# Stage 1 of a GroupNorm, convolution and 2-D LSTM kernel: group means three groups ahead, and the largest weight found by TensorE and VectorE

**Profiler page.** One profiled execution on the slowest core, in us unless ns is written; L12 is line 12 of the kernel. 1 busy time (PEld: TensorE's weight loads), 2 busy tenths in 40 slices (PEclk: granted clock), 3 DMA queues, 4 the chain that ended last, 5 costly groups with the idle time before them and its releaser, 6 DMA issues.

```text
span 2279.3 us, 52220 instructions
## 1 busy us (share of the span) xinstructions
PE 1853.6 (81%) x20315; PEld 1357.7 (60%) x20315; DVE 1913.7 (84%) x5255; ACT 1062.7 (47%) x2249; POOL 599.6 (26%) x954
## 2 busy tenths in 40 slices
PE   6998859996555544789998888999898888899876
PEld 3443324442111112678987787877788777799875
DVE  4879757886878877788889999999999999988886
ACT  2755636676000001555554555544454555555554
POOL 3434323342111111222223222122222222222221
PEclk9999979998877776799999999999999999999995
DMA  7666555662798893333242222221222222221221
GB/s 301 253 232 253 217 198 208 248 237 92 261 350 302 306 350 64 30 46 59 49 75 55 57 61 66 66 68 28 67 63 59 58 54 53 47 63 41 45 31 12
DMA packets 331270, 292.10 MB, mean 128 GB/s; under 512 B 267280, under 2 KB 304400, under 8 KB 325392
## 3 DMA queue, kind: packets, MB, share of 16 engines
q1 hardware_dynamic: 329296, 263.62, 38.3%
q10 hardware_dynamic: 1728, 25.17, 2.6%
HBM read 187.63 MB, written 92.28 MB: 123 GB/s over the span
## 4 chain that ended last, share of the span: by engine, by line
DVE 47%; ACT 7%; PE 3%; issue 3%; DMA 0%; POOL 0%; SPq 0%; POOLq 0%; ACTq 0%
DVE h_split L1056 9%; DVE kept L1015 7%; DVE cell L1033 7%; DVE h L1043 7%; ACT tanh_c L992 7%; DVE h_split L1047 6%; DVE kept_sum L1020 5%; DVE new L1026 5%; PE gates_ps L922 3%; DVE hsum L1066 3%; ACT gates L984 1%; PE gates_ps L929 0%; DMA x<-skewed_last 0%; SPq L870 0%; POOL xhat L900 0%
## 5 line engine op out<-in xcount | busy, mean ns | idle before, releaser
L922 PE MATMUL gates_ps<-h_split,gate_w_split 128*128 128x28 f16 (+46 forms) x7422 | 455.3, 210 | 108.5 <-DVE h_split L1047 102.9
L922 PE MATMUL gates_ps<-x_split,gate_w_split 128*128 128x26 f16 (+48 forms) x7350 | 533.7, 224 | 2.1 <-DVE x_split L999 2.1
L912 POOL TENSOR_TENSOR x<-x,h 128x36 f32<-128x36 f32 (+31 forms) x490 | 238.9, 488 | 1020.2 <-DVE h L1043 1020.2
L236 PE MATMUL conv_ps<-x_in,toep 128*128 128x512 f32 x1024 | 468.1, 612 | 21.8 <-POOL x_in L211 21.8
L922 PEld LDWEIGHTS gates_ps<-x_split,gate_w_split 128*128 128x128 f16 x7350 | 464.5, 99 | 10.4 <-DVE x_split L999 2.2
L922 PEld LDWEIGHTS gates_ps<-h_split,gate_w_split 128*128 128x128 f16 x7422 | 368.3, 98 | 155.8 <-DVE h_split L1047 132.8
L992 ACT ACTIVATE tanh_c<-cell 128x36 f32<-128x36 f32 (+31 forms) x490 | 155.0, 316 | 621.3 <-DVE cell L1033 619.0
L984 ACT ACTIVATE gates<-gates_ps,ps_scale 128x144 f32<-128x144 f32 (+31 forms) x490 | 338.8, 691 | 41.2 <-PE gates_ps L922 39.8
L236 PEld LDWEIGHTS conv_ps<-x_in,toep 128*128 128x128 f32 x1024 | 194.0, 194 | 248.0 <-issue 225.6
L922 PE MATMUL gates_ps<-hsum,gate_w_split 128*128 128x154 f16 (+60 forms) x2169 | 224.4, 249 | 64.6 <-DVE hsum L1066 64.3
L571 PE MATMUL y_ps<-h_in,w_plain 128*128 128x512 f32 x256 | 167.8, 765 | 129.0 <-POOL h_in L600 58.9
(11 more groups left out here) (100 smaller groups left out, 1967.9 us busy)
## 6 DMA issues: line engine op xcount, KB each, us to landing
x_in<-x_tiles SPq DMA_DIRECT2D x32, 2312.0 KB, 8.8
conv_scratch<-soft SPq DMA_DIRECT2D x32, 1024.0 KB, 6.0
h_in<-conv_scratch SPq DMA_DIRECT2D x64, 512.0 KB, 3.7
xr_in<-x_res SPq DMA_DIRECT2D x64, 512.0 KB, 4.4
toep<-toeplitz SPq DMA_DIRECT2D x32, 512.0 KB, 9.9
x_scratch<-skewed ACTq DMA_DIRECT2D x8, 2048.0 KB, 17.3
x_scratch<-skewed_last ACTq DMA_DIRECT2D x4, 2048.0 KB, 18.0
x<-x_scratch SPq DMA_DIRECT2D x3, 512.0 KB, 6.0
```

The costliest lines, as they stand in the source:

```text
L236: mm = pe.matmul(conv_ps[m % CONV_RING][:, bb * TILES:(bb + 2) * TILES], toep[g % SLOTS][:, c, right, :], rhs, start=(right == 0), stop=(r ...
L912: pool.tensor_tensor(x, x, h[d % 2][:, b0:b1, 1 + i0:1 + i0 + n], ALU.add).then_inc(out_added, 1)
L922: return pe.matmul(gate_ps[g], w_split[:, w_half, part, GATES.index(g), :], rhs, start=start, stop=stop, skip_group_check=True)
```

**Old kernel.**

- median of 3 runs: 2285.28 us (2283.82 to 2285.35)
- the profiled execution's own time: 2281.12 us
- its span in the trace: 2279.3 us
- mean granted TensorE clock: 0.923
- TensorE busy, whole span: 1853.6 us (81%)
- VectorE busy: 1913.7 us (84%)
- GpSimd busy: 599.6 us (26%)
- TensorE busy in 300 to 350 us: 26.41 us of 50, granted clock 0.76
- TensorE busy in 350 to 400 us: 47.93 us of 50, granted clock 1.00
- TensorE busy in 120 to 230 us (groups with corner taps): 99.80 us of 110, granted clock 0.96

**Task.**

```python
# x: (4, 128, 128, 128) f32, NHWC
def _gn(v, G=32, eps=1e-5):                       # 32 groups of 4 channels
    g = v.reshape(B_, H_, W_, G, C_ // G)
    m = mean(g, axis=(1, 2, 4)); s = var(g, axis=(1, 2, 4))
    return ((g - m) / sqrt(s + eps)).reshape(v.shape)

# layer 0, on n = _gn(x): 7x7 circular depthwise convolutions
b_t = conv(n, B_kernel) * sigmoid(conv(n, gate_B_kernel))
a_t = A_kernel_spatial * sigmoid(conv(n, gate_A_kernel))
... log-space scan of 8 steps over softplus(a_t), softplus(b_t) ...
x = x + h_final @ W_out + b_out
# layer 1, on _gn(x): 2-D LSTM over the 128 x 128 cells, 5 gates, weights (128, 128) each
x = x + lstm2d(_gn(x), wf0, uf0, bf0, ..., bc)
```

**Change tried.** The partial means and their matmul run three groups ahead (`MEAN_AHEAD = 3`), the squares and the variance stay two ahead. In TensorE's order the square sum now stands after channel 2 and the mean sum after channel 3; in VectorE's order the squares stand before the product of channel 1 and the means behind `extra`. `mv` has two buffers. The largest weight over the partitions is found without GpSimd: VectorE scales an identity matrix (a new 64 KB input) by each partition's maximum, TensorE spreads that diagonal with the matrix of ones, and VectorE takes the maximum of the row.

```diff
+MEAN_AHEAD = 3
@@ stage1, sync
             sp.dma_start(keep["bias"][:], lstm_b).then_inc(w_loaded, 16)
+            sp.dma_start(eye[:], identity).then_inc(w_loaded, 16)
@@ stage1, gpsimd
                 op.then_inc(normed, 1)
-                if g == W_MAX_GROUP:
-                    hold(pool, w_part_max, 1, held)
-                    pool.partition_all_reduce(w_max[:, 1:2], w_max[:, 0:1], P, bass.bass_isa.ReduceOp.max
-                                              ).then_inc(w_all_max, 1)
@@ stage1, tensor
+            def spread_weight_max():
+                pe.wait_ge(w_part_max, 1)
+                pe.matmul(wmax_ps, all_ones[:], max_diag[:], start=True, stop=True).then_inc(w_all_max, 1)
+
             pe.wait_ge(ones_set, 1)
-            for g in range(STAT_AHEAD):
+            for g in range(MEAN_AHEAD):
                 sum_of_means(g)
-                sum_of_squares(g)
+                if g < STAT_AHEAD:
+                    sum_of_squares(g)
             for g in range(G):
                 pe.wait_ge(normed, g + 1)
...
                 channel(g, 2)
                 if g + STAT_AHEAD < G:
-                    sum_of_means(g + STAT_AHEAD)
+                    sum_of_squares(g + STAT_AHEAD)
                 channel(g, 3)
-                if g + STAT_AHEAD < G:
-                    sum_of_squares(g + STAT_AHEAD)
+                if g == W_MAX_GROUP + 1:
+                    spread_weight_max()
+                if g + MEAN_AHEAD < G:
+                    sum_of_means(g + MEAN_AHEAD)
@@ stage1, vector
             def largest_weights():
-                dve.wait_ge(w_loaded, 48)
+                dve.wait_ge(w_loaded, 64)
                 chain(dve.tensor_scalar(w_abs[:].bitcast(I32), w[:].bitcast(I32), 0x7FFFFFFF, None, ALU.bitwise_and))
-                dve.tensor_reduce(w_max[:, 0:1], w_abs[:], mybir.AxisListType.X, ALU.max).then_inc(w_part_max, 1)
+                chain(dve.tensor_reduce(w_max[:, 0:1], w_abs[:], mybir.AxisListType.X, ALU.max))
+                dve.tensor_scalar(max_diag[:], eye[:], w_max[:, 0:1], None, ALU.mult).then_inc(w_part_max, 1)
@@
             def weight_scale():
                 dve.wait_ge(w_all_max, 1)
-
+                chain(dve.tensor_reduce(w_max[:, 1:2], wmax_ps, mybir.AxisListType.X, ALU.max))
@@
-            for g in range(STAT_AHEAD):
+            for g in range(MEAN_AHEAD):
                 part_means(g)
-                part_squares(g)
-                variance(g)
+                if g < STAT_AHEAD:
+                    part_squares(g)
+                    variance(g)
             for g in range(G):
                 multiply(g, 0)
                 if g + STAT_AHEAD < G:
-                    part_means(g + STAT_AHEAD)
+                    part_squares(g + STAT_AHEAD)
                 multiply(g, 1)
                 extra(g)
-                if g + STAT_AHEAD < G:
-                    part_squares(g + STAT_AHEAD)
+                if g + MEAN_AHEAD < G:
+                    part_means(g + MEAN_AHEAD)
                 multiply(g, 2)
```

More of the change, by code:

```diff
@@ L88, in kept_buffers, with stage1 @@
     }
-def stage1(nc, keep, x_tiles, toeplitz, corner_x, corner_kernels, lstm_w, lstm_b, lstm_b_row, conv_out, stats_out):
+def stage1(nc, keep, x_tiles, toeplitz, corner_x, corner_kernels, identity, lstm_w, lstm_b, lstm_b_row, conv_out, stats_out):
     with ExitStack() as ctx:
@@ L109, in stage1 @@
         bn = sb("bn", [P, B, 6])
-        mv = sb("mv", [P, B, 2])
+        mv = [sb(f"mv{s}", [P, B, 2]) for s in range(2)]
         dev = sb("dev", [P, B])
@@ L119, in stage1 @@
         w_max = sb("w_max", [P, 4])
+        eye = sb("eye", [P, P])
+        max_diag = sb("max_diag", [P, P])
         w_scale = sb("w_scale", [P, 1])
@@ L127, in stage1 @@
         ssq_ps = ctx.enter_context(nc.psum_tensor("ssq_ps", [P, 512], F32))
+        wmax_ps = mean_ps[:, 2 * P:3 * P]
         x_loaded = [sem(f"x_loaded{s}") for s in range(SLOTS)]
@@ L222, in sum_of_means @@
                 pe.wait_ge(part_mean, g + 1)
-                pe.matmul(mean_ps[:, 0:B], all_ones[:], mv[:, :, 0], start=True, stop=True).then_inc(sum_mean, 1)
+                pe.matmul(mean_ps[:, 0:B], all_ones[:], mv[g % 2][:, :, 0], start=True, stop=True).then_inc(sum_mean, 1)
             def sum_of_squares(g):
@@ L293, in part_means @@
                 for b in range(B):
-                    op = dve.bn_aggr(mv[:, b, :], bn[:, b, :])
+                    op = dve.bn_aggr(mv[g % 2][:, b, :], bn[:, b, :])
                 op.then_inc(part_mean, 1)
@@ L305, in part_squares @@
                 dve.wait_ge(dev_step, 3 * g + 1)
-                dve.tensor_tensor(dev[:], mv[:, :, 0], shift_scale[s][:, 0, :], ALU.add).then_inc(dev_step, 1)
+                dve.tensor_tensor(dev[:], mv[g % 2][:, :, 0], shift_scale[s][:, 0, :], ALU.add).then_inc(dev_step, 1)
                 dve.wait_ge(dev_step, 3 * g + 2)
@@ L309, in part_squares @@
                 dve.wait_ge(dev_step, 3 * g + 3)
-                dve.tensor_tensor(ssq[:], dev[:], mv[:, :, 1], ALU.add).then_inc(part_ssq, 1)
+                dve.tensor_tensor(ssq[:], dev[:], mv[g % 2][:, :, 1], ALU.add).then_inc(part_ssq, 1)
             def variance(g):
@@ L1090, in _, with build @@
                         kept_parts(k + 1)
-def build(nc, out, x_tiles, toeplitz, x_res, corner_x, corner_kernels, w_out, b_out, group_mean, lstm_w, lstm_b, lstm_b_row):
+def build(nc, out, x_tiles, toeplitz, x_res, corner_x, corner_kernels, w_out, b_out, group_mean, identity, lstm_w, lstm_b, lstm_b_row):
     conv = nc.dram_tensor("conv_scratch", (G * 2, P, B * TILES), F32, kind="Internal").ap()
@@ L1100, in build @@
         kept = kept_buffers(nc, ctx)
-        stage1(nc, kept, x_tiles, toeplitz, corner_x, corner_kernels, lstm_w, lstm_b, lstm_b_row, conv, stats)
+        stage1(nc, kept, x_tiles, toeplitz, corner_x, corner_kernels, identity, lstm_w, lstm_b, lstm_b_row, conv, stats)
         x2_last = ctx.enter_context(nc.sbuf_tensor("skewed_last", [P, S_LEN], F32))
@@ L1183 @@
         "group_mean": np.kron(np.eye(G, dtype=np.float32), np.full((GC, GC), 1.0 / GC, np.float32)),
+        "identity": np.eye(C, dtype=np.float32),
         "lstm_w": np.stack([np.stack([a[c1 + k + g] for g in GATES], 1) for k in "wu"], 1).reshape(C, -1),
```

**Forecast.** The prediction took TensorE to set the pace in stage 1, with gains there reaching the end. Its terms, -23.7 - 6 - 4 + 5.5 + 0.7 = -27.5 us, gave 2257.8 us; it predicted 2258 us, range 2250 to 2268.

**Effect.** Run time went up by 1.4%.

The change makes the kernel slower: 2315.22 us (2311.65 to 2316.87) against 2284.55 us before, a ratio of 1.0138 with a 95% interval of 1.0116 to 1.016. The profiled execution's span went from 2279.3 to 2315.1 us. The granted TensorE clock over the span went from 0.923 to 0.918.

A forecast was written before the change was run, and what follows sets the result against it.

The forecast's parts named there:

- The hole at group 18: Stage 1: TensorE idles 21.81 us because GpSimd, stuck around the all-reduce, normalises group 18 late; removing the all-reduce gives -23.7 us.
- The later start: Kernel start: TensorE needs group 2's means before its first convolution, which moves from 21.78 to near 27 us; +5.5 us.
- the same sum in another order: Seven tap groups: VectorE's work from first product to last statistic is only reordered, TensorE stands about as long; no change expected.
- The small waits outside the taps: TensorE's waits for VectorE's statistics: about six mean waits go, -6 us, and some 4 us of square waits in groups 17 to 23.
- The late loads: Smaller risk: the load for the means of g + 3 lands after 11.6 us at worst, exceeding the channels' 14.2 us now and then.
- The way to a slower kernel: GpSimd's stall stays, start costs 5.5 us, late loads hold TensorE about 1 us in most groups: 2291 us; slower overall: 0.02.

**Why the prediction was wrong.**

**The hole at group 18 (forecast -23.7 us): right.** With the largest weight found by VectorE and TensorE alone, the kernel before fell by 25.2 us to 2257.6 us.

**The later start (forecast +5.5 us): right.** The first convolution moved from 21.78 to 27.19 us, +5.4 us.

**The step that failed: in the groups with corner taps VectorE's work was taken to be "the same sum in another order", with nothing lost, and in the others small waits were only to fall away.** Both were worked out with the durations that the operations had in their old places. The means three groups ahead cost 57.6 us in all, and 52 us beside the start. Between the normalisations of groups 3 and 17, which takes in all seven tap groups, the changed kernel needs 259.2 us where the kernel before with the all-reduce taken away alone needs 230.9 us; from group 17 to 31 it needs 245.5 instead of 216.4 us. Three things made this up:

1. The squares moved in front of the second product, where GpSimd normalises. There their operations with two SBUF operands were held: the last took 0.96 us in the mean instead of 0.16, the first 0.67 instead of 0.47. The 0.47 was a sign: in 11 of its 32 groups the kernel before had this operation at 1.06 us. With those operands in PSUM, alone, the changed kernel fell by 27.8 us to 2287.4 us.
2. In the same place the squares rewrite a buffer whose last content is still being stored. The store is that of the statistics four groups earlier. In the old place it had always landed, so no row of the trace before showed this wait; in the new place it is 27.2 us, 19.2 of them after 300 us, and 2.9 us in a late group. With eight buffers instead of four, alone, the kernel fell by 26.7 us to 2288.5 us. Both together gave 31.9 us and not the sum, since either alone brings the squares nearly in time.
3. In the tap groups the means stand behind the taps, where the squares stood before, and the taps moved forward in their place. TensorE stood 3.4 us for statistics in such a group, in two pieces; now it stands 5.5 us, 4.5 of them in one piece at the group's end. With causes 1 and 2 taken away it is still 5.1 us in one piece, and the taps, now beside GpSimd, take 5.69 instead of 4.21 us. With the means in front of the taps in seven groups, alone, the changed kernel fell by 33.0 us to 2282.2 us; on top of the other two edits this was worth 48.2 us and gave 2235.2 us. That is more than the 28.3 us lost between groups 3 and 17, since it also takes away the waits that the kernel before had in tap groups.

**Main cause.** The new order of VectorE's work makes the statistics late, through operations that GpSimd now holds and through a wait for a store: the two edits against these gave 31.9 of the 57.6 us back. Against the kernel before with the all-reduce taken away alone, TensorE waited 34.7 us more for them, and its convolutions were busy 23.0 us longer for the same matmuls, at a granted clock of 0.90 instead of 0.95 between 120 and 290 us. These 57.7 us, read from two traces, stand against the 25.2 us that the all-reduce gave back. A wait that ends the group costs more than its own length: behind 4.5 to 5.1 us of standing the clock was at the lower level for part of the next matmuls (24 took 13.2 to 13.4 us where they take 10.56 us at full clock). The forecast's sum left the clock out in these groups altogether.

**The small waits outside the taps (forecast -10 us): wrong.** The last four groups took 16.0 to 18.1 us instead of 14.2 and 15.5 us by turns, and groups 17 to 31 together lost 29.1 us. With eight buffers and the deviation in PSUM the last groups took 14.2 to 14.5 us, as the forecast had them, but the whole stretch was still 4.6 us longer than with the all-reduce taken away alone; with the means in front of the taps as well it was 1.2 us shorter.

**The late loads, named as a risk: did not happen.** Past the start no wait of VectorE for `x_in` stands in the profile, though a load still landed 11.0 us after its issue at worst.

**The way to a slower kernel that the prediction named** was GpSimd's stall staying. It did not stay; the slowdown came from elsewhere. (The 2291 us given for that case are 2285.3 + 5.5; the late loads of about 1 us in most groups are not added up in it.)

With eight buffers and the deviation in PSUM the kernel took 2283.4 us, still 25.8 us more than with the all-reduce taken away alone. How these divide was only read from the trace: waits for statistics 18.2 us more (4.8 us of it at the start; the longer taps, 1.5 us in each of seven groups, are in it too), and 11.2 us of slower convolutions. That is 29.4 us and so not an exact account. No run took the longer taps away by themselves.

**What to carry to other kernels.**

Work moved to another place of an in-order engine need not keep its duration: look at what the other engines and queues are doing at the new place, and re-read every wait that moves with it, above all the ones that never show in the trace because they were met early. A statistic that another engine stands on goes in front of side work, and the side work in front of something that has slack: one moved call in seven groups was worth 33 us alone and 48 us behind the other two edits, more than the 27.5 us that the whole change was meant to bring. A buffer ring that is just deep enough for one order may be too short for another; eight small buffers instead of four brought 26.7 us.

**What the runs showed of the hardware.**

Small VectorE operations with both operands in SBUF waited for GpSimd's running instruction to its end. In this timeline of the kernel after, GpSimd's four instructions of about 1.30 us, shown as one row, end at 251.71, 253.00, 254.31 and 255.59 us each by itself; the two slow operations end at 253.01 and 254.32 us:

```profile
250.41 5.18 POOL L216 TENSOR_SCALAR x_in<-x_in,shift_scale 128x1152 f32<-128x1152 f32 x4 [0.21 <-POOL shift_scale L211]
...
252.25 0.14 DVE L312 TENSOR_SCALAR shift_scale<-mean_ps 128x4 f32<-128x4 f32 x1
252.43 0.58 DVE L315 TENSOR_TENSOR dev<-mv,shift_scale 128x4 f32<-128x4 f32 x1
253.04 0.16 DVE L317 TENSOR_TENSOR dev<-dev 128x4 f32<-128x4 f32 x1
253.24 1.08 DVE L319 TENSOR_TENSOR ssq<-dev,mv 128x4 f32<-128x4 f32 x1
```

The operation on PSUM at 252.25 is not held. The Trainium skill, "SBUF — State Buffer", section "Who interferes with whom", says that a VectorE instruction with two SBUF inputs contends with a GpSimd instruction that reads SBUF, and that the shared ports are an exclusive lock; this case agrees by those ends, and by the 0.16 us with one operand in PSUM. One thing stays open: the squaring at 253.04, whose operands are in SBUF too (twice the same tile), went through in 0.16 us, 0.06 us into GpSimd's third instruction. That the tile is the same is not the reason by itself, since one squaring of the kernel before took 1.08 us (at 20.00 us, beside a normalisation).

A small store behind a large load on one queue released its waiter late: issued at 495.21 us, 0.9 us behind the load, it let VectorE go at 504.74 us, 9.5 us later, while the load itself took 9.4 us to land. The Trainium skill, "DMA: Bandwidth & Descriptors", section "Queues, rings and completion order", says that an engine takes descriptors in ring order, which agrees.

GpSimd's all-reduce of one value a partition was recorded with 0.38 us, but stood behind 26.95 us and in front of 8.36 us in which GpSimd did nothing that the profile shows. Not all of the 26.95 us is the operation's own, since the kernel has GpSimd wait there for VectorE's maximum, which came at 314.24 + 1.49 = 315.73 us in the kernel before:

```profile
314.24 1.49 DVE L369 TENSOR_REDUCE w_max<-gate_w_abs 128x1 f32<-128x1280 f32 x1
```

From there to the all-reduce's record at 323.79 us are 8.1 us, so some 17 us with the record and the time behind it. GpSimd's next normalisation could have begun at about 308.2 us, when its variance was there; 7.5 us of its delay are the wait for VectorE. Taking away the all-reduce and this wait together brought 25.2 us; no run separates them.
